# Squares of the norms on ScalarE, layer norms in two halves of their tiles, RMS norms with the weight multiplied ahead

**Trace summary.** How to read it: one execution, slowest core, us unless ns; L and a number is a source line. 1 busy time by engine, 2 the same in 40 slices (tenths; PEclk the granted TensorE clock), 3 DMA queues, 4 the chain that set the end, 5 groups by cost and what they waited for, 6 DMA issues and landing times. The chain is left out here.

```text
span 2899.5 us, 37779 instructions
## 1 busy us (share of the span) xinstructions
PE 2098.4 (72%) x14604; PEld 1410.7 (49%) x14604; DVE 1717.7 (59%) x3444; ACT 760.4 (26%) x1565; POOL 121.2 (4%) x336
## 2 busy tenths in 40 slices
PE   4676672793788888844663996975878887967938
PEld 4665660563544544444552655862334343446626
DVE  2323336636666566365347536565998898867466
ACT  1121221120344445300111431223312323122214
POOL 2000000000100100000102200000000000000000
PEclk9855665795678678555555556995555555567969
DMA  3101002000000000000000000003000000000000
GB/s 81 37 1 36 36 1 53 6 1 0 1 1 1 1 1 1 1 0 0 1 1 0 1 1 1 1 1 77 13 7 7 7 1 0 1 1 1 1 1 9
DMA packets 15478, 28.36 MB, mean 10 GB/s; under 512 B 7756, under 2 KB 13635, under 8 KB 14549
## 3 DMA queue, kind: packets, MB, share of 16 engines
q1 hardware_dynamic: 14787, 25.87, 3.4%
q0 software_dynamic: 512, 0.03, 0.0%
HBM read 22.95 MB, written 2.95 MB: 9 GB/s over the span
## 5 line engine op out<-in xcount | busy, mean ns | idle before, releaser
L2033 DVE TENSOR_REDUCE l2a_score<-ps 128x96 f32<-128x1536 f32 (+2 forms) x252 | 391.9, 1598 | 60.0 <-PE ps L1945 34.8
L1942 PE MATMUL ps<-l2a_moving,l2a_steady 60*128 60x512 bf16 x684 | 243.3, 613 | 57.5 <-ACT l2a_moving L2132 26.8
L631 ACT ACTIVATE l0f_probs_t<-ps 96x384 f32<-96x384 f32 x336 | 159.5, 489 | 176.8 <-PE ps L559 118.3
L716 DVE TENSOR_REDUCE l0f_neg_max<-ps 96x1 f32<-96x288 f32 (+4 forms) x240 | 129.4, 552 | 108.3 <-PE ps L539 100.1
L559 PE MATMUL ps<-l0f_qT,l0f_kT 99*96 99x384 bf16 x336 | 137.2, 418 | 11.5 <-DVE l0f_qT L623 9.4
L539 PE MATMUL ps<-l0f_kT,l0f_qT 96*96 96x288 bf16 (+4 forms) x448 | 141.1, 358 | 3.8 <-DVE l0f_neg_half L716 3.8
L1986 PEld LDWEIGHTS ps<-l2a_v,l2a_weightT 128*128 128x128 f32 (+3 forms) x400 | 93.4, 321 | 39.7 <-issue 32.5
L1986 PE MATMUL ps<-l2a_v,l2a_weightT 128*128 128x64 f32 (+3 forms) x400 | 109.7, 433 | 0.0
L536 PE MATMUL ps<-mask,ident 96*96 96x96 bf16 (+2 forms) x304 | 82.9, 273 | 33.8 <-DVE l0f_neg_max L716 17.6
L2097 ACT ACTIVATE l2a_powers<-l2a_best,l2a_neg_max 128x8 f32<-128x8 f32 x72 | 21.6, 301 | 311.4 <-DVE l2a_neg_max L2055 311.4
L1963 PE MATMUL ps<-pack_w,l2a_weight 128*128 128x128 f32 x200 | 62.3, 436 | 55.4 <-DVE l2a_weight L2050 47.6
(11 more groups left out here) (676 smaller groups left out, 4708.3 us busy)
## 6 DMA issues: line engine op xcount, KB each, us to landing
fno_mixw<-in_fw_mix SPq DMA_DIRECT2D x4, 2304.0 KB
txt_weights<-in_pack_up SPq DMA_DIRECT2D x2, 1294.0 KB, 12.1
l_parts<-l2p_split SPq DMA_DIRECT2D x8, 216.0 KB, 5.1
l_loose_q<-l_parts SPq DMA_DIRECT2D x24, 72.0 KB, 2.5
l_loose<-l_parts SPq DMA_DIRECT2D x8, 216.0 KB
l_loose<-in_c_sum_moving SPq DMA_DIRECT2D x1, 936.0 KB
l_loose<-in_c_sum_moving SPq DMA_DIRECT2D x1, 864.0 KB
pack_w<-in_pack_w SPq DMA_DIRECT2D x1, 752.0 KB, 4.8
```

What stands on the lines that cost most here:

```text
L631: act.activation(probs_t[:, j % (2 * G), :, :], ps[0:Q, 4 + j % 2, 0:E * Q].rearrange("p (e n) -> p e n", e=E), ACT.Exp).then_inc(probs_re ...
L716: dve.tensor_reduce(out, src, AX.X, ALU.max, negate=True).then_inc(reduced, 1)
L1942: mm = pe.matmul(dst, steady[rows_p, b % 2, 128 * t:128 * t + 128], moving[rows_p, b % 2, 512 * u:512 * u + 512], start=True, stop=(u < t))
L2033: dve.tensor_reduce(score[:, i % 3, R * u0:R * u1], src, AX.X, ALU.max).then_inc(reduced, 1)
```

**Old kernel.**

- time, median of 3 runs: 2898.81 us (2895.13 to 2903.05)
- time of the profiled execution: 2901.32 us
- its span: 2899.5 us
- mean granted TensorE clock: 0.655

**Reference program.**

```python
def _layernorm(x, g, b):
    mu = jnp.mean(x, axis=-1, keepdims=True)
    var = jnp.mean(jnp.square(x - mu), axis=-1, keepdims=True)
    return (x - mu) * jax.lax.rsqrt(var + LN_EPS) * g + b
...
def _rmsnorm(v, w):
    return v * jax.lax.rsqrt(jnp.mean(v * v, axis=-1, keepdims=True) + EPS_RMS) * w
...
h = h + _L0_attn_ref(_layernorm(h, axis=-1), ...)
h = h + _L0_ffn_ref(_layernorm(h, axis=-1), ...)
h = h + _L1_attn_ref(_layernorm(h, axis=-1), ...)
h = h + _L1_ffn_ref(_layernorm(h, axis=-1), ...)
h = h + _L2_attn_ref(_layernorm(h, axis=-1), ...)
h = h + _L2_ffn_ref(_layernorm(h, axis=-1), ...)
h = h + _L3_attn_ref(_layernorm(h, axis=-1), ...)
h = h + _L3_ffn_ref(_layernorm(h, axis=-1), ...)
```

**Patch.** The squares move from VectorE to ScalarE, in two instructions of 12 tiles each (in the layer of groups of 16, halves of the groups). In a layer norm the first sum, the subtraction and the sum of the squares are cut in the same halves, and the subtraction of each half signals ScalarE without a wait behind it on VectorE. In an RMS norm VectorE multiplies the input with the weight while ScalarE squares the input; the multiplication with the weight behind the inverse root is gone. Two semaphores for each stage carry the hand-over. ScalarE's streams get a call of `squares.scalar` for each norm, in the order in which VectorE comes to them; stage l0p has a ScalarE stream for the first time.

```diff
+class Squares:
+    def __init__(self, sg):
+        self.sources_ready, self.squares_ready = sg.sem("squares_sources_ready"), sg.sem("squares_ready")
+        self.asked = self.made = 0
+    def ask(self, ins):
+        ins.then_inc(self.sources_ready, 1)
+        self.asked += 1
+    def scalar(self, act, sq, src):
+        g = src.shape[1] // 2
+        for h in range(2):
+            self.made += 1
+            act.wait_ge(self.sources_ready, self.made)
+            act.activation(sq[:, g * h:g * h + g, :], src[:, g * h:g * h + g, :], ACT.Square).then_inc(self.squares_ready, 1)
 def layer_norm(...):
-    link(dve.tensor_reduce(mean, x, AX.X, ALU.add))
-    link(dve.scalar_tensor_tensor(out, wide(mean.unsqueeze(2), [p, g, w]), -1.0 / w, x, ALU.mult, ALU.add))
-    link(dve.tensor_tensor(sq, out, out, ALU.mult))
-    link(dve.tensor_reduce(var, sq, AX.X, ALU.add))
+    parts = [slice(0, g // 2), slice(g // 2, g)]
+    for c in parts:
+        link(dve.tensor_reduce(mean[:, c], x[:, c, :], AX.X, ALU.add))
+        squares.ask(dve.scalar_tensor_tensor(out[:, c, :], wide(mean[:, c].unsqueeze(2), [p, g // 2, w]), -1.0 / w, x[:, c, :],
+                                             ALU.mult, ALU.add))
+    for h, c in enumerate(parts):
+        dve.wait_ge(squares.squares_ready, squares.asked - 1 + h)
+        link(dve.tensor_reduce(var[:, c], sq[:, c, :], AX.X, ALU.add))
     link(dve.tensor_scalar(var, var, 1.0 / w, eps, ALU.mult, ALU.add))
     rsqrt(dve, link, inv, var, tmp)
     link(dve.tensor_tensor(out, out, wide(inv.unsqueeze(2), [p, g, w]), ALU.mult))
 def rms_norm(...):
-    link(dve.tensor_tensor(sq, x, x, ALU.mult))
+    squares.asked += 2
+    dve.sem_inc(squares.sources_ready, 2)
+    link(dve.tensor_tensor(out, x, weight, ALU.mult))
+    dve.wait_ge(squares.squares_ready, squares.asked)
     link(dve.tensor_reduce(var, sq, AX.X, ALU.add))
     link(dve.tensor_scalar(var, var, 1.0 / w, eps, ALU.mult, ALU.add))
     rsqrt(dve, link, inv, var, tmp)
-    link(dve.tensor_tensor(out, x, wide(inv.unsqueeze(2), [p, g, w]), ALU.mult))
-    link(dve.tensor_tensor(out, out, weight, ALU.mult))
+    link(dve.tensor_tensor(out, out, wide(inv.unsqueeze(2), [p, g, w]), ALU.mult))
```

More of the change, by code:

```diff
@@ L125, in rsqrt, with layer_norm, rms_norm @@
         link(dve.scalar_tensor_tensor(y, tmp, 1.5, y, ALU.add, ALU.mult))
-def layer_norm(dve, link, out, x, sq, st, eps):
+class Squares:
[11 more added lines that the diff above has]
+            act.activation(sq[:, g * h:g * h + g, :], src[:, g * h:g * h + g, :], ACT.Square).then_inc(self.squares_ready, 1)
+def layer_norm(dve, link, out, x, sq, st, eps, squares):
     p, g, w = x.shape
     mean, var, inv, tmp = (st[0:p, j, 0:g] for j in range(4))
-    link(dve.tensor_reduce(mean, x, AX.X, ALU.add))
-    link(dve.scalar_tensor_tensor(out, wide(mean.unsqueeze(2), [p, g, w]), -1.0 / w, x, ALU.mult, ALU.add))
-    link(dve.tensor_tensor(sq, out, out, ALU.mult))
+    parts = [slice(0, g // 2), slice(g // 2, g)]
[6 more added lines that the diff above has]
+        link(dve.tensor_reduce(var[:, c], sq[:, c, :], AX.X, ALU.add))
+    link(dve.tensor_scalar(var, var, 1.0 / w, eps, ALU.mult, ALU.add))
+    rsqrt(dve, link, inv, var, tmp)
+    link(dve.tensor_tensor(out, out, wide(inv.unsqueeze(2), [p, g, w]), ALU.mult))
+def rms_norm(dve, link, out, x, sq, st, eps, weight, squares):
+    p, g, w = x.shape
+    var, inv, tmp = (st[0:p, j, 0:g] for j in range(3))
+    squares.asked += 2
+    dve.sem_inc(squares.sources_ready, 2)
+    link(dve.tensor_tensor(out, x, weight, ALU.mult))
+    dve.wait_ge(squares.squares_ready, squares.asked)
     link(dve.tensor_reduce(var, sq, AX.X, ALU.add))
@@ L138, in layer_norm @@
     link(dve.tensor_tensor(out, out, wide(inv.unsqueeze(2), [p, g, w]), ALU.mult))
-def rms_norm(dve, link, out, x, sq, st, eps, weight):
-    p, g, w = x.shape
-    var, inv, tmp = (st[0:p, j, 0:g] for j in range(3))
-    link(dve.tensor_tensor(sq, x, x, ALU.mult))
-    link(dve.tensor_reduce(var, sq, AX.X, ALU.add))
-    link(dve.tensor_scalar(var, var, 1.0 / w, eps, ALU.mult, ALU.add))
-    rsqrt(dve, link, inv, var, tmp)
-    link(dve.tensor_tensor(out, x, wide(inv.unsqueeze(2), [p, g, w]), ALU.mult))
-    link(dve.tensor_tensor(out, out, weight, ALU.mult))
 def affine(dve, link, x, gamma, beta):
@@ L774, in layer0_gates @@
                 gated = sg.sem("gated")
-                passes = TurnedPasses(sg, ps, ident, TT)
+                passes, squares = TurnedPasses(sg, ps, ident, TT), Squares(sg)
                 aoT = sg.sb("aoT", [128, 2, 12, Q])
@@ L811, in _ @@
                     link(dve.tensor_tensor(yb, yb, wide(rb, [Q, B, T * D]), ALU.add))
-                    layer_norm(dve, link, by_head(xa), by_head(ya[:, :, :]), by_head(sqa[:, :, :]), sta, 1e-8)
+                    layer_norm(dve, link, by_head(xa), by_head(ya[:, :, :]), by_head(sqa[:, :, :]), sta, 1e-8, squares)
                     affine(dve, link, by_head(xa), rows_h(rows["l0f_g"]), rows_h(rows["l0f_b"]))
@@ L820, in _ @@
                     link(dve.tensor_tensor(xa, xa, ya[:, :, :], ALU.add))
-                    layer_norm(dve, link, by_head(ya[:, :, :]), by_head(xa), by_head(sqa[:, :, :]), sta, 1e-8)
+                    layer_norm(dve, link, by_head(ya[:, :, :]), by_head(xa), by_head(sqa[:, :, :]), sta, 1e-8, squares)
                     affine(dve, link, by_head(ya[:, :, :]), rows_h(rows["l0f_fg"]), rows_h(rows["l0f_fb"]))
@@ L832, in _ @@
                     link(dve.tensor_tensor(ha, ha, ya[:, :, :], ALU.add))
-                    layer_norm(dve, link, xa, ha, sqa[:, :, :], sta, 1e-5)
+                    layer_norm(dve, link, xa, ha, sqa[:, :, :], sta, 1e-5, squares)
                 @block.scalar
@@ L844, in _ @@
                     act.activation(gate[:, :, :], gate[:, :, :], ACT.Exp).then_inc(scalar_done, 1)
-                    for j in range(3):
+                    squares.scalar(act, by_head(sqa[:, :, :]), by_head(xa))
+                    for j in range(2):
                         passes.scalar(act, j)
+                    squares.scalar(act, by_head(sqa[:, :, :]), by_head(ya[:, :, :]))
+                    passes.scalar(act, 2)
                     act.wait_ge(vector_done, 2)
                     act.activation(fgate[:, :, :], fgate[:, :, :], ACT.Exp).then_inc(scalar_done, 1)
+                    squares.scalar(act, sqa[:, :, :], xa)
                 @block.tensor
@@ L1094, in _ @@
                     link(dve.tensor_tensor(in_banks(ya), passes.result(D), in_banks(xa), ALU.add))
-                    layer_norm(dve, link, xa, ya, sqa[:, :, :], sta, 1e-5)
+                    layer_norm(dve, link, xa, ya, sqa[:, :, :], sta, 1e-5, squares)
                     affine(dve, link, xa, over_tiles(rows["l1a_g1"]), over_tiles(rows["l1a_b1"]))
@@ L1099, in _ @@
                     link(dve.tensor_tensor(in_banks(ya), passes.result(D), in_banks(ya), ALU.add))
-                    layer_norm(dve, link, xa, ya, sqa[:, :, :], sta, 1e-5)
+                    layer_norm(dve, link, xa, ya, sqa[:, :, :], sta, 1e-5, squares)
                     affine(dve, link, xa, over_tiles(rows["l1a_g2"]), over_tiles(rows["l1a_nb2"]))
                     link(dve.tensor_tensor(ha, ha, xa, ALU.add))
-                    layer_norm(dve, link, xa, ha, sqa[:, :, :], sta, 1e-5)
-                    rms_norm(dve, link, ya, xa, sqa[:, :, :], sta, 1e-6, over_tiles(rows["l1f_w1"]))
+                    layer_norm(dve, link, xa, ha, sqa[:, :, :], sta, 1e-5, squares)
+                    rms_norm(dve, link, ya, xa, sqa[:, :, :], sta, 1e-6, over_tiles(rows["l1f_w1"]), squares)
                 @block.scalar
@@ L1113, in _ @@
                            .then_inc(hidden_ready, 1)
+                    for _ in range(3):
+                        squares.scalar(act, sqa[:, :, :], xa)
                 @block.tensor
@@ L1188, in experts @@
                 part_sum = sg.sb("part_sum", [Q, 2, CH, D])
+                squares = Squares(sg)
                 xa = x_all[:, :, :, :].rearrange("p b t d -> p (b t) d")
@@ L1204, in _ @@
                     if gated:
-                        rms_norm(dve, link, ya[:, :, :], xa, sqa[:, :, :], sta, 1e-6, over_tiles(rows["l1f_w2"]))
+                        rms_norm(dve, link, ya[:, :, :], xa, sqa[:, :, :], sta, 1e-6, over_tiles(rows["l1f_w2"]), squares)
                     else:
-                        layer_norm(dve, link, xa, ha, sqa[:, :, :], sta, 1e-5)
+                        layer_norm(dve, link, xa, ha, sqa[:, :, :], sta, 1e-5, squares)
                     if soft:
-                        layer_norm(dve, link, ya[:, :, :], xa, sqa[:, :, :], sta, 1e-5)
+                        layer_norm(dve, link, ya[:, :, :], xa, sqa[:, :, :], sta, 1e-5, squares)
                         affine(dve, link, ya[:, :, :], over_tiles(rows["l3f_g"]), over_tiles(rows["l3f_b"]))
@@ L1279, in _ @@
                     if norm_after:
-                        layer_norm(dve, link, xa, ha, sqa[:, :, :], sta, 1e-5)
```

(14 more changed lines are left out.)

**Forecast.** VectorE's chain was taken to bound the stretches with norms. Layer norms 16.5 us plus RMS norms 3.5 us made 20 us off 2898.8, thus 2879 us, 8 times in 10 between 2871 and 2888.

**After the run.** New time over old: 0.9881, so faster.

The changed kernel takes 2860.95 us as the median of 4 executions (2853.26 to 2875.05), the kernel before 2897.81 us beside it. The ratio is 0.9881, with a 95% interval of 0.985 to 0.9912: faster, by more than was forecast. The execution that was profiled is the slowest of the four: 2875.05 us, with a span of 2873.2 us.

What follows compares the result with a forecast made beforehand.

Steps and rivals of the forecast that it cites:

- the matmuls stay: Whole kernel: affine steps, inverse roots and matmuls keep their time, so the norms' 20 us come straight off 2898.8 us.
- Thirteen give 16.5 us: Layer norms: 7.14 us of large VectorE steps become 5.85 us, about 1.3 us gained each, for thirteen layer norms.
- a layer norm gains by the cut in halves: Layer norms: ScalarE's half squares (0.84 us each) hide under VectorE's work on the other half; about 1.3 us gained each.
- an RMS norm gains 1.75 us: RMS norms: one 1.79 us step goes, the weight multiplication covering both squares (1.78 us); two norms give 3.5 us.
- no table load is added: ScalarE's squares: a load (1.28 us) may come behind a Gelu or Silu, but ahead of need, so nothing was counted.
- all norms lie on the critical path: Stretches with norms: VectorE's chain sets the end while TensorE and ScalarE stand nearly idle; all 15 norms count.

**Why the prediction was wrong.**

The forecast was 2879 us, between 2871 and 2888, faster with a chance of 0.89. The kernel took 2860.95 us. The direction and the mechanism were right; the time it started from and the number of layer norms were not, and the range missed.

**The main cause of the measured gain is VectorE's shorter chain in the norms**, 24.2 us. In the traces a layer norm's four large steps went from 7.14 to 5.75 us, 15 times, and an RMS norm lost 1.67 us, twice. When 24.4 us of VectorE work were put back into the norms, with the squares left on ScalarE, the kernel took 2895.8 +- 3.4 us on the mean, as against 2892.5 +- 1.2 us before the change. With about half put back (12.6 us) it took 2880.9 +- 1.4 us.

**The first step that failed: the gain taken off 2898.8 us, with "the matmuls stay".** I took the time before, a median of three executions within 8 us, as a fixed sum of which only the norms change. But the matmul stages of the same code don't have a fixed length. TensorE's granted clock changes between its two levels (1.2 and 2.4 GHz) at times that differ from one execution to the next. The attention stage of the first feed-forward layer, 2939 matmuls, took 514.80 us in one trace of the kernel before and 498.57 us in another, with 218 and 259 us at the higher level. Over 64 executions the kernel before has a mean of 2892.5 us and spreads from 2875.62 to 2914.43 us. So 6.3 of the 18 us of the miss were in the number that I started from, and 2.1 us more are the luck of the first four executions of the changed kernel against all its 14 (mean 2863.0 +- 3.0 us). The page on the tensor engine in the Trainium skill ("TensorE: Matmul & The Clock Gate", section "What's actually happening") says that the clock is granted by recent activity and that the length of the slow stretch differs from run to run, and puts the cost of the ramp under 1% of a typical span. The traces agree that the slow stretches differ from run to run (218 and 259 us at the higher level in that one stage). The spread of one unaltered kernel, another quantity than that ramp, is (2914.43 - 2875.62) / 2892.5 = 1.3% here.

**The second step that failed: "Thirteen give 16.5 us".** There are 15 layer norms, and each gained 1.39 us: 20.9 us, 4.4 us more than forecast. Two norms too few are 2.8 us of that. The rest is the size: I had 7.14 to about 5.85 us, which is 1.3 us each (13 of them are 16.9 us; I wrote 16.5). I charged each of the six half steps as if linked, that is with a wait behind it. The two subtractions carry no wait, and what follows starts 0.88 us after them instead of 0.98. Against that stands a wait of about 0.08 us for the second square. The Trainium skill gives for VectorE's steps, where they queue behind each other, a slope and a fixed cost ("Vector Engine (DVE) Microarchitecture Reference", section "Measured stream behaviour on trn2"); by it I estimate 768 x 1.0417 + 75 = 875 ns, and the trace agrees with its 0.88 us. The same section says that ScalarE and VectorE working on disjoint tiles at once each keep their full rate; the traces agree, as the half squares took 827 to 844 ns beside VectorE's work in the changed kernel and 826 to 845 ns in the kernel without halves, where VectorE stood still during those of the layer norms.

With both steps put right the chain gives 2892.5 - 24.2 = 2868.3 us. The miss of 18 us is thus 6.3 us from the start, 4.2 us from the norms (24.2 us in place of 20), 2.1 us of luck and 5.3 us that stay open. Moved down by one of the two alone, the range would begin at 2864.7 or 2866.8 us; by both, at 2860.5 us, just under the measured time.

**That a layer norm gains by the cut in halves.** Right, and shown: with the squares on ScalarE but no halves, VectorE waited 1.70 us for them, the four steps took 7.02 us, and the kernel 2891.1 +- 3.7 us. Moving work to an idle engine saved nearly nothing (0.12 us) until there was other work to do meanwhile.

**That an RMS norm gains 1.75 us, its weight multiplication covering the squares.** Right in kind; measured 1.67 us, since the signal ahead of the weight multiplication costs VectorE about 0.12 us.

**That no table load is added.** Right: 12 loads before and after, and squares behind an exponential, a Gelu and a Silu without one of their own.

**That all norms lie on the critical path.** The stages show it where TensorE's clock stood at its lower level throughout: a stage with two layer norms lost 2.79 us, one with three 4.18 us, and one with three and an RMS norm 5.84 us, each the gain of its norms to 0.02 us. For the other layer norms, in stages whose clock was raised for a time, it fits the times of the whole kernel but isn't shown one by one.

**What stays open: 5 us.** The chain alone gives 2868.3 us, and the changed kernel's mean of 14 is 5.3 us lower, 1.6 standard errors of the difference (3.2 us). It may be chance, or the shifted stages meet the raised clock better on average. For chance speaks that the variants lie on the line of the chain within one standard error of the difference: half put back 2880.9 against 2880.9 us, all put back in the norms 2895.8 against 2892.7 us, 21.4 us put back in one lump at the very end, which leaves the earlier stages where the change has them, 2889.9 +- 4.6 against 2889.7 us, the layer norm not cut in halves 2891.1 against 2887.4 us. The kernel with the lump less its lump is 2868.5 us, 5.5 us above the changed kernel though the two are the same up to the lump. But its error is as large as the question. That the squares on ScalarE give the 5 us by themselves has little for it: with the squares kept there and the chain's time put back, the kernel was 3.1 us above the line and not 5.3 us under it. On the other side, counted from the changed kernel's own mean the time rose by more than was put back: 32.8 +- 4.5 us for 24.4, 17.9 +- 3.3 us for 12.6, 26.9 +- 5.5 us for the lump of 21.4. The three differences share that one mean, so they are the same 5 us told again. Not one of these runs shows a systematic shift of the raised clock by the change, and none rules it out.

**What to carry to other kernels.**

Moving a step of a serial chain to an idle engine gave almost nothing here while the chain waited for it (0.12 of 1.79 us): cut the step, so that the chain's own work on the other part covers the hand-over, and count the fixed cost of each cut (here six half steps of 0.88 to 0.98 us in place of four of 1.79 us). Charge a step without a wait behind it less than a linked one. Count the places that a change touches in the trace and not in one's head: the instructions of each engine on the page before and after (28 and 34 more here) give the number of norms. And before a change of under 1% is sized against "the time before", look at how much executions of the same kernel differ and widen the range by it: take the gain from stages that repeat to 0.1 us in every trace, and the spread from those that follow the clock.

**What was not expected of the hardware.**

The same 2939 matmuls of one stage took between 497.74 and 514.80 us in eight traces, with 253 and 218 us at the higher clock; all of them had the same instructions and the same VectorE busy time to 1 us (303.85 to 304.70 us in those shown). A stage of 1124 matmuls took about 199.3 us where its clock was never raised and 190.13 us with 17 us of raised clock. Against that, stages at 0.50 throughout repeat to 0.1 us (a stage of two changed layer norms took 24.26, 24.25 and 24.26 us in three traces), even with two engines handing halves to each other.
